# Loads reordered and staging buffers dealt anew in the preparation of an eight-core cross-attention kernel

### What does this kernel compute?

```python
q = (layernorm(x) @ Wq.T + bq).reshape(B, T, H, D).transpose(0, 2, 1, 3)
k = (ctx @ Wk.T + bk).reshape(B, S, H, D).transpose(0, 2, 1, 3)
v = (ctx @ Wv.T + bv).reshape(B, S, H, D).transpose(0, 2, 1, 3)
scores = einsum('bhtd,bhsd->bhts', q, k) * scale + attn_mask
probs = softmax(where(pad, -inf, scores))
x = x + tanh(gate) * (einsum('bhts,bhsd->bhtd', probs, v) @ Wo.T + bo)
```

### What does the change do?

All context tiles and the own context are loaded ahead of group 0. The attention mask is loaded after tile 5. The filling (768 KB) and `later_pack` (348 KB) are loaded after group 0, and signal semaphores of their own. The staging buffers are dealt so that tile 3 takes buffer 2, tile 5 buffer 1, tile 7 buffer 2, with the waits to match. The high half of the queries is stored once in place of twice; each query load becomes three, two of which read that same half (so a group has 14 loads, and had 10). ScalarE's wait for all key stores moves from the start of the attention to its first folded group.

```diff
-KEY_BUFFER = [0, 1, 0, 1, 2, 3, 0, 1]
+KEY_BUFFER = [0, 1, 0, 2, 3, 1, 0, 2]
...
     for p0 in (0, 64):
-        sp.dma_start(w.queries[p0:p0 + AUG, g % KEPT0, :, :],
-                     w.qd[:, h0:h0 + 4, b * T:(b + 1) * T]).then_inc(w.group_loaded[g % KEPT0], 16)
+        for row, source, count in ((0, 0, D0), (D0, 0, D0), (PAD_ROW, PAD_ROW, AUG - PAD_ROW)):
+            sp.dma_start(w.queries[p0 + row:p0 + row + count, g % KEPT0, :, :],
+                         w.qd[source:source + count, h0:h0 + 4, b * T:(b + 1) * T]).then_inc(w.group_loaded[g % KEPT0], 16)
...
                 load(3)
-                sp.dma_start(w.filling[:, :, :], dram["mask_fill"]).then_inc(attn_loaded, 16)
                 load(2)
                 sp.dma_start(pad8[:, :], dram["pad"]).then_inc(later_loaded, 16)
-                sp.dma_start(m.packs["later_pack"][:, :], dram["later_pack"]).then_inc(later_loaded, 16)
...
                 load(4)
-                for t in range(TT):
-                    sp.dma_start(w.attn_mask[:, t, :], dram["attn_mask"][:, t, :]).then_inc(attn_loaded, 16)
                 sp.wait_ge(mask_step, ZEROED + 3 * MASK_ROUNDS + 1)
...
                 load(5)
+                for t in range(TT):
+                    sp.dma_start(w.attn_mask[:, t, :], dram["attn_mask"][:, t, :]).then_inc(attn_loaded, 16)
                 load(6)
-                sp.wait_ge(rows_stored, 16 * 5)
+                load(7)
+                sp.dma_start(ctx[:, :, :], dram["ctx"]).then_inc(ctx_loaded, 16)
+                sp.wait_ge(rows_stored, 16 * 4)
                 sp.wait_ge(const_loaded, 16 * 5)
                 sp.wait_ge(keys_stored[0], 32)
                 load_queries0(sp, w, 0)
                 load_keys0(sp, w, 0)
-                load(7)
-                sp.dma_start(ctx[:, :, :], dram["ctx"]).then_inc(ctx_loaded, 16)
+                sp.dma_start(w.filling[:, :, :], dram["mask_fill"]).then_inc(x_loaded[0], 16)
+                sp.dma_start(m.packs["later_pack"][:, :], dram["later_pack"]).then_inc(first_loaded, 16)
...
                 def keys(nb):
-                    if nb in (2, 3):
-                        act.wait_ge(keys_stored[nb - 2], 32)
-                    if nb == 4:
+                    if nb == 2:
+                        act.wait_ge(keys_stored[0], 32)
+                    if nb == 3:
                         act.wait_ge(mask_step, ZEROED + 3 * MASK_ROUNDS)
-                    if nb >= 6:
+                    if nb >= 5:
                         act.wait_ge(keys_stored[nb - 4], 32)
...
-                    for row, part in ((0, 0), (D0, 0), (AGAIN, 1)):
+                    for row, part in ((0, 0), (AGAIN, 1)):
...
-                act.wait_ge(later_loaded, 16 * 3)
+                act.wait_ge(first_loaded, 16 * 2)
                 nc.scalar.activation(m.gates[:, :], m.gates[:, :], ACT.Tanh).then_inc(s.tanh, 1)
...
-                pool.wait_ge(attn_loaded, 48)
-                for part in (w.attn_mask[:, :, :], w.filling[:, :, :]):
-                    nc.gpsimd.tensor_scalar(part, part, FAR, -FAR, ALU.min, ALU.max).then_inc(attn_clamped, 1)
+                pool.wait_ge(attn_loaded, 32)
+                nc.gpsimd.tensor_scalar(w.attn_mask[:, :, :], w.attn_mask[:, :, :], FAR, -FAR, ALU.min, ALU.max
+                                        ).then_inc(attn_clamped, 1)
+                pool.wait_ge(x_loaded[0], 32)
+                nc.gpsimd.tensor_scalar(w.filling[:, :, :], w.filling[:, :, :], FAR, -FAR, ALU.min, ALU.max
+                                        ).then_inc(attn_clamped, 1)
```

More of the change, by code:

```diff
@@ L246, in prepare0 @@
         kst = [sb(f"p0_kst{i}", [P, 2, KW], F16) for i in range(2)]
+        raw = sb("p0_raw", [P, 2, per_round, T])
         xT, q32 = sb("p0_xT", [P, TOK]), sb("p0_q32", [P, 2, BANK])
         ctxT = [sb("p0_ctxT0", [P, KW]), sb("p0_ctxT1", [P, KW]), xT[:, 0:KW]]
-        raw = sb("p0_raw", [P, 2, per_round, T])
         spare = raw[:, :, :, :].rearrange("p r k t -> p (r k t)").bitcast(F16)
@@ L433, in keys @@
                 def keys(nb):
-                    if nb in (2, 3):
-                        dve.wait_ge(keys_stored[nb - 2], 32)
-                    if nb >= 6:
+                    if nb == 2:
+                        dve.wait_ge(keys_stored[0], 32)
+                    if nb >= 5:
                         dve.wait_ge(keys_stored[nb - 4], 32)
@@ L488, in _ @@
                     if nb == 2:
-                        dve.wait_ge(later_loaded, 16 * 3)
+                        dve.wait_ge(later_loaded, 16 * 2)
                         dve.wait_ge(mask_step, ZEROED + 3 * MASK_ROUNDS)
@@ L528, in attend0 @@
     piece_loaded, piece_step = s.sem("c1_piece_loaded"), s.sem("c1_piece_step")
-    GROUP_LOADS = 16 * 10
+    GROUP_LOADS = 16 * 14
     with ExitStack() as stack:
@@ L751, in take_folded @@
                     act.wait_ge(fold_full, gr + 1)
+                    if gr == 0:
+                        for i in range(4):
+                            act.wait_ge(w.keys_stored[i], 32 * (B // 4))
                     nc.scalar.copy(w.folded[:, gr, :], psF[:, 0:T])
                 fill_first(0)
-                for i in range(4):
-                    act.wait_ge(w.keys_stored[i], 32 * (B // 4))
                 for it in range(HEADS + 2):
```

### What does the profiler show before the change?

The page is one execution under the profiler, slowest core; times in us unless marked ns, Lnnn a source line. Parts: engine busy times, 40 slices in busy tenths (PEclk is TensorE's granted clock), DMA queues, the critical chain, the costliest instruction groups (busy, mean ns, idle before and its releaser), DMA issues. The chain is left out here.

```text
span 1116.2 us, 28545 instructions; the slowest of 8 cores (1103.1 to 1116.2 us)
## 1 busy us (share of the span) xinstructions
PE 984.7 (88%) x10912; PEld 471.6 (42%) x10912; DVE 897.7 (80%) x3123; ACT 761.9 (68%) x1079; POOL 221.8 (20%) x194
## 2 busy tenths in 40 slices
PE   5676999999999999999999999987255699999967
PEld 3552333333333333333333333336044355656646
DVE  6536999999999999999999999916897777765225
ACT  3352699999999999999999999972251244445431
POOL 2201011111000000000000000001451187888810
PEclk8876799999999999999999999997575699999967
DMA  8952111212111111111111111003500312202010
GB/s 263 289 196 95 21 42 38 53 39 46 26 21 29 23 26 23 27 24 22 29 23 27 23 26 26 6 1 113 196 1 1 73 40 48 58 21 51 2 52 6
DMA packets 78806, 59.31 MB, mean 53 GB/s; under 512 B 42772, under 2 KB 70118, under 8 KB 78285
## 3 DMA queue, kind: packets, MB, share of 16 engines
q1 hardware_dynamic: 75933, 49.09, 17.4%
q10 hardware_dynamic: 2736, 8.39, 2.0%
HBM read 40.74 MB, written 9.09 MB: 45 GB/s over the span
## 5 line engine op out<-in xcount | busy, mean ns | idle before, releaser
L733 ACT ACTIVATE a_probs<-psS 128x1024 f32<-128x1024 f32 (+2 forms) x512 | 428.2, 862 | 44.2 <-PE psS L649 41.2
L779 DVE CUSTOM_DVE_ANT_0 a_junk<-psT,a_mask 128x384 f16<-128x384 f32 (+1 forms) x683 | 372.5, 572 | 9.0 <-PE psT L621 8.8
L664 PE MATMUL psX<-a_probs,a_values 128*9 128x256 f32 x3072 | 238.1, 382 | 1.1 <-ACT a_probs L733 1.1
L649 PE MATMUL psS<-a_queries,a_keys 64*128 64x256 f16 x1664 | 215.6, 274 | 1.6 <-ACT psS L741 0.8
L621 PE MATMUL psT<-a_keys,a_queries 64*128 64x384 f16 (+1 forms) x683 | 206.2, 345 | 0.8 <-DVE a_top L779 0.4
L779 DVE CUSTOM_DVE_ANT_0 a_junk<-psX,a_mask 128x384 f16<-128x384 f32 (+1 forms) x341 | 194.7, 571 | 5.1 <-PE psX L621 5.0
L634 PE MATMUL psS<-a_mask_t,a_stack 128*64 128x512 f16 (+1 forms) x1024 | 146.9, 367 | 0.3 <-ACT a_probs L733 0.2
L741 ACT COPY psS<-a_filling 128x1024 f32<-128x1024 f32 x128 | 130.2, 1017 | 5.6 <-PE psS L686 1.5
L621 PE MATMUL psX<-a_keys,a_queries 64*128 64x384 f16 (+1 forms) x341 | 117.4, 344 | 1.0 <-DVE a_top L779 0.9
L794 DVE COPY psS<-a_filling 128x512 f32<-128x512 f32 x128 | 89.0, 695 | 20.2 <-ACT a_probs L733 18.9
L621 PEld LDWEIGHTS psT<-a_keys,a_queries 64*128 64x128 f16 x683 | 59.7, 94 | 98.3 <-issue 51.8
(11 more groups left out here) (395 smaller groups left out, 1371.8 us busy)
## 6 DMA issues: line engine op xcount, KB each, us to landing
p_ctxT<-in_ctx_t SPq DMA_DIRECT2D x6, 832.0 KB, 9.8
a_kd<-p_kst ACTq DMA_DIRECT2D x12, 416.0 KB, 9.9
a_keys<-a_kd SPq DMA_DIRECT2D x96, 51.0 KB
a_both<-a_made_first SPq DMA_DIRECT2D x32, 132.0 KB, 2.4
a_queries<-a_lowest SPq DMA_DIRECT2D x256, 0.5 KB, 2.2
a_queries<-a_qd SPq DMA_DIRECT2D x64, 52.0 KB
a_both<-a_made_last SPq DMA_DIRECT2D x32, 100.1 KB, 2.3
a_keys<-a_kd SPq DMA_DIRECT2D x96, 24.0 KB
```

What stands on the lines that cost most here:

```text
L649: ins = nc.tensor.matmul(m.psS[:, o:o + T], keys[r, 4 * buf + hh, key_cols(cs[x])], queries[r, buf, hh, :], start=False, stop=True, skip_g ...
L664: ins = nc.tensor.matmul(psO[o:o + VW, :], w.values[:, b, PROB_ORDER[at], h, :], probs[:, n % 2, at, :], start=(sl == 2), stop=False, skip ...
L733: nc.scalar.activation(dst, slot_chunks0(sl), ACT.Exp).then_inc(exp_done, 1)
L779: nc.vector.tensor_tensor_reduce(junk[:, (8 * n + i) % 3, 0:PIECE[j]], psA[(8 * n + i) % 3][:, 0:PIECE[j]], mask[:, t, PIECE_AT[j]:PIECE_A ...
```

### How long did it take before?

| | |
|---|---|
| time, median of 3 (lowest, highest) | 1111.91 us (1110.88, 1113.25) |
| profiled execution: time, span of its slowest core (core 0) | 1118.01 us, 1116.2 us |
| spans of the 8 cores | 1103.1 to 1116.2 us |
| PE, VectorE (DVE), ScalarE (ACT), GpSimd (POOL) busy on core 0 | 88%, 80%, 68%, 20% |
| DMA packets and bytes on core 0, whole span | 78806, 59.31 MB |
| of these in the first 130 us | 9280, 24.00 MB |

### What did the forecast say?

Two waits in the preparation before attention, 15.5 and 7.6 us, were taken as the bound. With a new end behind the group's loads, attention's start moves from 99.2 to 89.7 us, 9.5 us off: 1102.5 us, range 1096 to 1109.

### What happened to the run time?

New time over old: 0.9966, so close to no change.

| | before | after |
|---|---|---|
| time, median (lowest, highest) of 6 runs | 1112.10 us (1110.88, 1113.25) | 1108.59 us (1107.98, 1110.33) |
| ratio of after to before, 95% interval | | 0.9966 [0.9950, 0.9982] |
| profiled execution: time, span of its slowest core | 1118.01, 1116.2 us | 1108.26, 1106.5 us |
| VectorE's first instruction of attention on the 8 cores, mean (range) | 98.3 us (96.9 to 100.1) | 93.9 us (92.1 to 96.0) |
| first exponential on the 8 cores, mean | 118.5 us | 114.1 us |

The kernel is faster by 0.34%, some 3.8 us; 9.5 us were forecast, and 1108.59 us is inside the stated range (1096 to 1109) by 0.4 us only.

The account below looks back on a forecast made before the run.

Parts of the forecast that it names:

- The buffer wait (15.5 us) bounds the stage, and part of it comes off.: Preparation: ScalarE waits 15.5 us, until 56.5 us, as tile 3 reuses a buffer whose store has not landed; new buffers remove it.
- Most of it comes back as waits for transfers.: Preparation: most of the 15.5 us returns as waiting for transfers, DMA engines being 0.80 to 1.04 busy from 10 to 60 us.
- 1.6 MB leave the stretch, worth 6 us.: Preparation: one 512 KB query store leaves, 768 KB filling and 348 KB pack go behind the first group; 6 us at 280 GB/s.
- Tile 7's 7.6 us go.: Preparation: PE's 7.6 us wait for tile 7, queued behind the first group's key loads, nearly all goes, 7 us.
- The end moves to filling and pack behind the key loads.: End of preparation: filling and pack, issued only after the first group's loads, become what ends the stage, at 89 to 90 us.
- The group's loads hold the queue from 62 to 79 us, the last transfers land 9 us later, so attention starts at 89.7 us.: End of preparation: after these loads and transfers, a 1.5 us clamp or table load and tanh follow; 9.5 us come off.
- Four more query issues per group stay hidden in attention.: Attention: four further query issues per group, 1.6 us in some 31, stay hidden under three heads of lead.
- The strongest way to the other side: First group's loads, behind 3.3 MB, land late; filling and pack land at 101 us instead of 88: 1115 us; slower given 0.04.

### Why the direction was right and the size wrong

**What made it faster.** Tile 7 and the own context are now loaded ahead of group 0's keys. With these two loads alone moved, the kernel took 0.9943 [0.9926, 0.9960] of the time before. The full change, which has that move too, reached only 0.9966 [0.9950, 0.9982]. The two intervals overlap, so the times alone do not separate them. The first exponential of attention does, on the mean of the eight cores: 110.5 us with the one move, 114.1 us with the full change, 118.5 us before. It is a better measure than the start of attention, which can come early and then wait for keys: with the filling and the pack loaded ahead of the keys the start came 5.2 us earlier than in the changed kernel, but the first exponential only 1.3 us.

**Main cause of the small size.** The start of attention waits for the 768 KB filling and the 348 KB pack, and the change put both behind the key loads of group 0 (the first four heads), whose issues held SyncE's queue for 24.5 us on the mean of the eight cores (15.8 us before). Some 9.6 of these 24.5 us are four of the eight key loads: they cover 17 partitions and run on one DMA engine of 16, and the DMA share falls to 0.07, at 24 GB/s, while the next loads stand in the same queue. Before, tile 7 stood there; so the change moves the victim and leaves the cause. The other 14.9 us are the backlog ahead of the key loads, which was 6.7 us before: the forecast left this growth out. Cutting each of these loads into 16 + 1 partitions, for the first group alone, took the changed kernel from 0.9966 to 0.9885 [0.9837, 0.9934] of the time before, and the old kernel, in its old order, to 0.9915 [0.9876, 0.9954]: more by its mean than the whole change, though the intervals overlap.

**Step by step.**

- *The buffer wait (15.5 us) bounds the stage, and part of it comes off.* Wrong. With the new buffers alone the ratio is 0.9999 [0.9980, 1.0019]; with the change and the old buffers it is 0.9960. The wait came back as 11.30 us for tile 5's transfer, and tile 7's issue hung on the queue, not on the projections.
- *Most of it comes back as waits for transfers.* Right: 5.41 us for tile 5 and 4.59 us for tile 6 with the full change.
- *1.6 MB leave the stretch, worth 6 us.* Not seen: PE took tile 6 at 68.7 us on the mean of the cores, 69.9 before, so 1.3 us.
- *Tile 7's 7.6 us go.* Right: PE takes tile 7 with no wait, at 76.8 us on the mean (85.2 before).
- *The end moves to filling and pack behind the key loads.* Right in kind: they ended the stage, 8 us after the arithmetic (86.3 us on the profiled core).
- *The group's loads hold the queue from 62 to 79 us, the last transfers land 9 us later, so attention starts at 89.7 us.* This is the term that failed. On the profiled core the loads began early (the queries at 55.1 us), but their last issue ended at 82.6 us, not 79, and the pack landed at 94.5 us, 11.4 us after its issue and not 9. The start came at 95.2 us, so 5.4 us of the 9.5 us were lost there, and the sum left is 4.1 us, near the 4.4 us by which the start moved on the mean of the cores. The forecast had carried the hold of before, 15.8 us, over as if it were a fixed price. It has two parts, and cutting the loads of 17 partitions separates them (means of the eight cores): in the old order 15.8 us fell to 6.7, in the new order 24.5 fell to 14.9. So the one-engine loads cost 9.1 to 9.6 us in either order. What is left, while the backlog ahead drains, grew from 6.7 to 14.9 us, with the mask, tile 7 and the context now ahead and the loads issued 2.4 us earlier. The sum had put this growth at nothing; only its case for the other side named it. The pack landed 10.4 us after its issue on the mean, and 8.9 us with the loads cut, so most of that miss goes with the one-engine loads too, whose tail stood before it.
- *Four more query issues per group stay hidden in attention.* Right: 623.9 and 623.4 us from the first to the last exponential, though a group lasts some 19.5 us there (623.9 us for 32 groups) and not the 31 us of the forecast.
- *The strongest way to the other side, filling and pack landing at 101 us.* It did not happen in full, but it was the right mechanism at part of its size: the pack landed at 94.5 us, where the sum had 88 us.

These lines of the changed kernel's timeline, core 6, show the last five, the last three and the last one of the eight key issues:

```profile
72.85 9.75 SPq L212 DMA_DIRECT2D a_keys<-a_kd  x5
...
76.61 5.99 SPq L212 DMA_DIRECT2D a_keys<-a_kd  x3
...
79.50 3.10 SPq L212 DMA_DIRECT2D a_keys<-a_kd  x1
```

The five took 9.75 us. The loads alternate between 17 and 8 partitions: each of the three issues of 8 partitions, right behind one of 17, took 2.5 to 3.3 us, and the two of 17 partitions between them 0.3 us each.

Not tried: what the later mask and the single query store (512 KB less) give each; with the one move of tile 7 and context alone already at 0.9943, no gain of theirs is seen. Nor was the move of tile 7 and context run together with the cut key loads and with filling and pack left at their old, early place, so what that would give stays open.

### What carries over to other kernels?

When a load is late, look at what stands ahead of it in its queue, and at the DMA share in 2 us windows while it stands there. A share near one sixteenth (0.07 here) is the sign that a single engine is holding everybody up, and then the shape of that load is to be changed, not the order. Transfers of other queues can hide it: just before, from 78 to 82 us, the share was 0.57 and 0.64, while a store from ScalarE's queue, issued at 78.14 us, was under way. An order change only picks the next victim, so ask for every load that is moved back what it will stand behind and who waits for it. Removing a long wait pays only if what ends last does not hang on something else; compare the issue time of the last load before counting it.

### What did the runs show of the hardware?

By the share and the rate, a load of 17 partitions moved on one DMA engine: share 0.07, 24 GB/s, where the 16 engines reached 383 GB/s on the filling and the pack. Cut into 16 + 1, the same bytes held the queue for 6.22 us (12 issues) in place of 15.77 us (8 issues) in the old order, and 15.84 in place of 25.23 in the new.

The Trainium skill, page "DMA: Bandwidth & Descriptors", section "Why a DMA increments its semaphore by 16 and not by 1", says that the number of engines is the largest up to 16 that divides the size of the slowest dimension (of those that are not 1) on both sides, with 127 partitions running on 1 as an example. By that rule 17 partitions run on one engine and 16 on sixteen; the share of 0.07 and the gain of the cut agree.

The issue of a load can itself be held. This row is the changed kernel's view of the keys' tile on core 6 (ns of one issue: lowest, median, highest; then first and last start):

```profile
L212 SPq DMA_DIRECT2D a_keys<-a_kd x8: 260/1417/14771, 57.4 to 79.5; - x8
```

The second issue took 14.8 us (57.7 to 72.5 us), while the engines worked off the mask, tiles and the context ahead of it (share 1.00 from 60 to 70 us) and the first load of 17 partitions; the third took 0.26 us. So the length of an issue in the trace is here no cost of the load that is issued.
